# A convolution tap computed by ScalarE and GpSimd in the value stage of an attention and scan kernel

## What was changed

For tiles 1 and 2 a second tap leaves the DVE: ACT writes the weighted, shifted copy into a new buffer `prod`, and GpSimd adds `prod` to `acc`. There is one `prod` buffer; a product waits until the product before it has been added. The DVE's first tap on tile 1 or 2 now waits for GpSimd's addition. For tile 0 TensorE makes three taps in place of four, and the DVE one more, so the DVE has 6 + 7 + 7 = 20 operations per chunk. The order of the DVE's list follows from the counts: tile 0 comes third in a chunk, where it came seventh.

```diff
-V_PE_TAPS = (ALL_TAPS[:4], (), ())
+V_PE_TAPS = (ALL_TAPS[:3], ALL_TAPS[:2], ALL_TAPS[:2])
...
+        prod = sb(ctx, "v_prod", [128, NPX])
...
-                pool.wait_ge(s_yev, 3 * (1 + 4 * NCH))
-                for j in range(3):
-                    nc.gpsimd.memset(y[1][j][:, R + 1, :], 0.0).then_inc(s_edge, 1)
+                for c in range(NCH):
+                    for j in (1, 2):
+                        pool.wait_ge(s_acc, 2 * c + j)
+                        pool.wait_ge(s_prod, 2 * c + j)
+                        nc.gpsimd.tensor_tensor(acc[c % 2][j][:, :], acc[c % 2][j][:, :], prod[:, :], ALU.add).then_inc(s_second, 1)
+                    if c == NCH - 1:
+                        pool.wait_ge(s_yev, 3 * (1 + 4 * NCH))
+                        for j in range(3):
+                            nc.gpsimd.memset(y[1][j][:, R + 1, :], 0.0).then_inc(s_edge, 1)
...
+                def product(c, j):
+                    if 2 * c + j > 1:
+                        act.wait_ge(s_second, 2 * c + j - 1)
+                    dy, dx = V_PE_TAPS[j][1]
+                    tap = VEC_TAP + 3 * dy + dx
+                    nc.scalar.activation(prod[:, :].rearrange("p (r w) -> p r w", w=W), y[c % 2][j][:, dy:dy + R, dx:dx + W],
+                                         ACT.Copy, scale=v128[:, vec(j), tap:tap + 1]).then_inc(s_prod, 1)
...
                     start_acc(0, j)
+                    product(0, j)
...
-                        for j in (1, 2):
-                            start_acc(c + 1, j)
+                        start_acc(c + 1, 1)
+                        product(c + 1, 1)
+                        start_acc(c + 1, 2)
                         evict_taps(c + 1, 0)
                     for j in range(3):
                         if nxt:
                             evict_taps(c + 1, j + 1)
+                        if nxt and j == 0:
+                            product(c + 1, 2)
                         if prev:
                             square_and_copy(c - 1, 1, j)
...
-                            dve.wait_ge(s_acc, 2 * c + j)
+                            dve.wait_ge(s_second, 2 * c + j)
```

More of the change, by code:

```diff
@@ L696, in v_phase @@
     s_tap, s_tev = sem("v_taps_ready"), sem("v_taps_evicted")
+    s_prod, s_second = sem("v_products"), sem("v_products_added")
     s_acc, s_dw, s_diag = sem("v_acc_started"), sem("v_dw_ops"), sem("v_diag")
```

## What the kernel has to compute

```python
x = x + _L0_conv_ref(_gn(x), ...)   # attention over channels
...
qkv = conv_general_dilated(x, w_qkv, ...) + b_qkv              # 1x1
qkv = conv_general_dilated(qkv, w_dw, ..., feature_group_count=3 * C) + b_dw   # 3x3 depthwise
...
out = jnp.einsum('bhcd,bhdn->bhcn', attn, v)
out = conv_general_dilated(out, w_out, ...) + b_out
...
x = x + _L1_conv_ref(_gn(x), ...)   # scans
```

## Where the time went without the edit

| what | before |
|---|---|
| time, median of 3 runs | 7098.28 us (7095.69 to 7099.74) |
| the profiled execution | 7096.59 us, span 7094.8 us |
| busy over the span | PE 87%, DVE 81%, ACT 57%, POOL 5% |
| stretch of 1,500 us inside the value stage (3800 to 5300 us) | PE 1500.00 us, DVE 1500.00 us, ACT 930.27 us, POOL 0.00 us busy; granted TensorE clock 1.00 |
| DVE taps of the stage | 672 operations of 128x2048, first at 3659.3 us, last at 5384.1 us |

### Profiler output for the unedited kernel

The page is one execution under the profiler, slowest core; times in us unless marked ns, Lnnn a source line. Parts: engine busy times, 40 slices in busy tenths (PEclk is TensorE's granted clock), DMA queues, the critical chain, the costliest instruction groups (busy, mean ns, idle before and its releaser), DMA issues. The chain is left out here.

```text
span 7094.8 us, 69046 instructions
## 1 busy us (share of the span) xinstructions
PE 6168.1 (87%) x27814; PEld 3177.5 (45%) x27814; DVE 5761.3 (81%) x4623; ACT 4025.2 (57%) x4279; POOL 348.2 (5%) x671
## 2 busy tenths in 40 slices
PE   0388888889679888898869999999995999979998
PEld 0245555555445555555534444444442444434444
DVE  8577878777758787777769999999995888867776
ACT  0166666666546666666636665666665777722221
POOL 0000000000000000000000000000000111100000
PEclk9999999999899999999989999999997999989999
DMA  9556555565355655656524555545545999979997
GB/s 414 216 117 148 120 141 138 123 146 120 84 129 121 141 128 132 142 121 146 114 95 160 178 170 185 171 168 180 176 160 151 242 259 260 253 282 391 384 382 320
DMA packets 765807, 1331.54 MB, mean 188 GB/s; under 512 B 21328, under 2 KB 612144, under 8 KB 693808
## 3 DMA queue, kind: packets, MB, share of 16 engines
q1 hardware_dynamic: 728624, 1058.69, 43.9%
q0 software_dynamic: 36864, 268.45, 18.6%
HBM read 707.49 MB, written 301.99 MB: 142 GB/s over the span
## 5 line engine op out<-in xcount | busy, mean ns | idle before, releaser
L550 DVE SCALAR_TENSOR_TENSOR acc<-y,v,acc 128x2048 f32<-128x2048 f32 x1088 | 2495.4, 2347 | 764.3 <-DMA acc<-prod 629.7
L927 DVE SCALAR_TENSOR_TENSOR acc<-y,v,acc 128x2048 f32<-128x2048 f32 x672 | 1530.8, 2347 | 32.1 <-ACT acc L839 32.1
L455 ACT ACTIVATE y<-y_ps,bias_y 128x1024 f32<-128x1024 f32 x384 | 428.6, 1116 | 844.4 <-PE y_ps L385 725.8
L414 PE MATMUL tap_ps<-y,diag 128*128 128x512 f32 x2048 | 891.6, 593 | 0.0
L393 PE MATMUL t_ps<-ident,acc 128*128 128x128 f32 x3072 | 534.0, 287 | 390.2 <-ACT qk_t L462 258.2
L379 PE MATMUL y_ps<-x_hi,wq_hi 128*128 128x512 f32 x1536 | 784.5, 636 | 46.5 <-ACT y L455 45.1
L414 PEld LDWEIGHTS tap_ps<-y,diag 128*128 128x128 f32 x2048 | 382.3, 189 | 462.4 <-issue 462.4
L393 PEld LDWEIGHTS t_ps<-ident,acc 128*128 128x128 f32 x3072 | 331.6, 142 | 556.3 <-ACT qk_t L462 314.6
L462 ACT ACTIVATE qk_t<-t_ps 128x384 f32<-128x384 f32 x1024 | 458.2, 488 | 136.7 <-PE t_ps L393 75.4
L1254 ACT ACTIVATE w_x<-w_x,u_add,u_mul 128x2048 f32<-128x2048 f32 x96 | 192.4, 2084 | 591.9 <-DMA w_x<-x_d 591.9
L1062 ACT ACTIVATE h_u<-h_x,u_add,u_mul 128x1024 f32<-128x1024 f32 x192 | 417.7, 2241 | 183.8 <-DVE h_h L1156 162.3
(11 more groups left out here) (193 smaller groups left out, 7749.3 us busy)
## 6 DMA issues: line engine op xcount, KB each, us to landing
acc<-prod POOLq DMA_DIRECT2D x256, 1024.0 KB, 8.8
x_half<-xc SPq DMA_DIRECT2D x64, 1536.0 KB, 10.3
res<-xc SPq DMA_DIRECT2D x64, 1536.0 KB, 10.2
x_d<-xb SPq DMA_DIRECT2D x96, 1024.0 KB, 8.5
h_x<-x_d SPq DMA_DIRECT2D x96, 1024.0 KB, 9.1
part_d<-h_x SPq DMA_DIRECT2D x96, 1024.0 KB, 8.5
w_x<-x_d SPq DMA_DIRECT2D x48, 2048.0 KB, 17.0
w_p<-part_d SPq DMA_DIRECT2D x48, 2048.0 KB, 13.0
```

What stands on the lines that cost most here:

```text
L414: ins = nc.tensor.matmul(tap_ps[q % 2][:, :], diag[:, n, :], shifted(c, 0, tap, q * UR, UR), start=(n == 0), stop=(n == len(QK_PE_TAPS) - 1))
L455: nc.scalar.activation(at, y_ps[:, :, :].rearrange("p h (r w) -> p h r w", w=W), ACT.Identity, bias=bias_y[:, j, b:b + 1]).then_inc(s_yev, 1)
L550: nc.vector.scalar_tensor_tensor(a, shifted(c, j, tap, 0, R), weight(j, tap), a, ALU.mult, ALU.add).then_inc(s_dw, 1)
L927: nc.vector.scalar_tensor_tensor(a, y[s][j][:, dy:dy + R, dx:dx + W], v128[:, 3 if j < 2 else 4, tap:tap + 1], a, ALU.mult, ALU.add).then_ ...
```

## On the chip

Change in run time: +3.1%.

The kernel after takes 7318.93 us, median of 4 runs (7301.81 to 7320.92), against 7096.98 us (7091.75 to 7099.74) for the kernel before on the same chip: a ratio of 1.0308, 95% interval 1.029 to 1.0326. It is slower by 3.1%.

What follows compares the result with a forecast made beforehand. VectorE, saturated in the value stage, was taken to set the pace. Two GpSimd additions costing it 7.2 to 10.7 us per chunk, less a 2.27 us tap, add 158 to 270 us over 32 chunks: 7,315 us, range 7,170 to 7,440.

Steps and rivals of the forecast that it cites:

- What bounds the stage: Value stage: VectorE sets the pace, occupied throughout 1,500 us with no idle time ahead of the taps; TensorE also close to full.
- The sign: Whole kernel: slower, chance 0.83, since VectorE loses the whole length of each large GpSimd addition in the value stage.
- the exclusion: Row scan pair, applied to value-stage taps: one of the two engines stands still; two small operations took 1.17 us.
- The price of an addition: GpSimd's large addition in the value stage: two to three passes of 1.8 us, estimated at 3.6 to 5.4 us.
- The saving: Value stage: one of 21 taps per chunk leaves the VectorE, 32 x 2.27 = 73 us.
- the other side: Value stage: additions share ports element by element, costing VectorE under 1.1 us each; 7,025 us at no cost; faster 0.12.
- The middle of the range: Whole kernel: the forecast time of 7,315 us, within 7,170 to 7,440 us.
- The price per chunk: Value stage: two additions cost VectorE 7.2 to 10.7 us, less the 2.27 us tap: 4.9 to 8.4 us longer.
- GpSimd waiting for a pause: Value stage: if GpSimd must wait for a VectorE pause, its result comes late, adding some microseconds per chunk.

## Afterwards

### Why the prediction was right, and where a step was off

**The main cause.** The change made the kernel slower by 3.1% (ratio 1.0308) because GpSimd's two additions per chunk stop the VectorE for about their own length. A tap that meets an addition takes 6.6 us in place of 2.34. With GpSimd adding the product buffer to itself, away from the accumulator, a tap still lost 3.35 us. With the addition left out, and everything else of the change kept, every tap took 2.33 to 2.35 us and the kernel 7044.49 us, so the addition alone costs about 274 us. The spans account for it: 60 of the 640 taps lost 4.27 us each, which is 256 us. The other 4 additions were those for the first two chunks, where the VectorE waited for them; its waits ahead of the taps there, also those for the taps that TensorE makes, came to 54.5 us in place of 42.0. That is 256 + 12.5 = 268.5 us of the 274.9 between the two profiled spans; the rest lies mostly in the stages around the value stage, which the change does not touch.

**What bounds the stage.** The prediction said that the VectorE sets the pace and that nothing put on it can hide. That held: from 3900 to 5400 us the taps have no idle time ahead of them before or after, and what they lost lengthened the kernel.

**The sign, from 24-element operations.** The prediction read the exclusion from two tiny GpSimd additions in the row scan, of which one waited for a VectorE operation to end, and took from it that the VectorE would lose the whole length of a large one. The rows showed GpSimd waiting and not the VectorE, so which engine loses was a guess, and it came true: in the value stage an addition that asks during a tap waits for the end of that tap, and then the next tap stands still, 8.55 us per chunk in two taps. The Trainium skill (SBUF — State Buffer, Who interferes with whom) says that a VectorE instruction with two inputs in SBUF contends with a GpSimd instruction that reads SBUF, and not with one that only writes it. The runs agree: a GpSimd copy of 1.89 us cost the tap 1.63 us, while clears of 1.8 us cost it nothing. On the side of the VectorE, no run changed the inputs of a tap, but two traces speak for its second SBUF input. With the copy in place of the addition, 22 of the 64 copies began in the last quarter of a microsecond of a VectorE addition with one input in PSUM and one in SBUF, and neither of the two took longer. In the row scan of the kernel before, 62 of GpSimd's 64 small additions on `h_h` lay at least in part beside a VectorE addition of that kind and took 269 to 289 ns; the one that lay beside a `SCALAR_TENSOR_TENSOR` took 1,040 ns.

**The price of an addition.** It had no row and was bounded by two to three passes over the tile, 3.6 to 5.4 us. It measured 4.50 us by itself, and 4.27 us of that were lost to the VectorE. The Trainium skill (GPSIMD Engine Reference, Performance versus the Vector engine) has 4,497 ns for an addition of this size, and the shortest of the trace has 4,496 ns.

**The saving was sized too large.** The prediction counted 32 x 2.27 = 73 us for the tap that leaves the VectorE, and used the same number for its price on the other side, 7,025 us. With GpSimd's addition left out, the kernel gained 52 us and took 7044.49 us; with clears in its place, which stopped no tap, it took 7068.89 us. The missing 21 us are waits that the change brings: 9.9 us in the first chunk, where the VectorE waits longer, for products and for tile 0's taps, and 10.6 us of waits for TensorE ahead of the residual addition.

**The middle of the range.** 7,315 us was forecast and 7318.93 us measured, closer than the terms deserve; that is luck in part. The price per chunk was put at 4.9 to 8.4 us net and is 8.55 - 2.27 = 6.3 us, near the middle, but it was paid in 30 chunks of 32. Two terms that the sum did not hold made up for that: the 21 us of saving that did not come, and the 12.5 us of waits for the additions of the first two chunks.

**GpSimd waiting for a pause.** The prediction allowed for GpSimd being kept out while the VectorE runs back to back. This happened to one addition of 64, the first one for the second chunk, which took 20.97 us; the VectorE then waited 4.47 us for it, so it does not decide the time.

### What to carry to other kernels

An engine with little work is no free place if its operations stop those of the engine that sets the pace. Before moving work from a saturated VectorE to GpSimd, compare the length of the GpSimd operation with what the VectorE saves: here 2 x 4.27 us were paid for 2.27 us. Look at the longest duration of a line and not at its mean or the engine's busy share, because an operation that stands still counts as busy; and a small pair of the same kinds of operations elsewhere in the trace may show the collision before anything is built.

### What was not expected of the hardware

The same GpSimd addition over 2,048 float32 elements took 4.50 us with two different inputs and 3.60 us when both inputs and the output were one buffer; a copy took 1.89 us and a clear 1.81 us.

Who wins between the two engines was not the same everywhere. In the steady chunks an addition that asked during a tap ran as soon as that tap ended. This one of the kernel after, the first for the second chunk, asked at 3704.22, while the VectorE ran the taps of the first chunk, and was kept out until that run of 18 taps was over (timelines of GpSimd and of the VectorE):

```profile
3704.22 20.97 POOL L759 TENSOR_TENSOR acc<-acc,v_prod 128x2048 f32<-128x2048 f32 x1 [28.64 <-ACT v_prod L856]
...
3680.01 40.82 DVE L947 SCALAR_TENSOR_TENSOR acc<-y,v,acc 128x2048 f32<-128x2048 f32 x18 [2.05 <-ACT acc L862]
```

The run ends at 3720.83 and the addition at 3725.19, 4.36 us later, about its length by itself. It had waited some 16 us through the ends of seven taps. The kernel in which GpSimd added the product buffer to itself and the one in which it copied that buffer show it once each as well, with 20.07 and 18.38 us. Why the VectorE keeps GpSimd out there, and not in the later chunks, stays open.
